# Loads and first passes of an attention and feed-forward block laid out anew

### What does this kernel compute?

```python
xn = layernorm(x)                                # x: 16 x 256 x 256
qkv = xn @ qkv_w.T + qkv_b                       # q, k, v: 16 heads of 16
q, k = q * emb, k * emb                          # emb: sines and cosines by position
attn = softmax(where(causal, q @ k.T / 4, -inf))
att = (attn @ v) @ out_w.T + out_b
Wg, Wu, Wd = LUT[codes] * scales                 # 4-bit codes, one scale for 32 of them; 2048 hidden
ffn = (gelu(xn @ Wg.T) * (xn @ Wu.T)) @ Wd.T
out = x + att + ffn
```

### What was edited?

The identity for the transposes goes second in the load queue. The weights of q and k are two loads with a semaphore each. The scales of slice 0 are loaded straight from the input, broadcast over partitions, and split on the chip for that slice alone; the load and the split of all scales, which slices 1 to 11 use, come later in the queue and in ScalarE's and GpSimd's order. VectorE's and ScalarE's first passes are in another order, the bias is scaled on GpSimd, two casts go from VectorE to ScalarE, two late GpSimd operations move behind the last tile, an unused third of the masks is no longer loaded, and two of the opening matmuls, which hold no data, are gone.

```diff
-WARM = 13
+WARM = 11
...
+        def scale_there(s):
+            if s == 0:
+                return first_scale_low, 1
+            return scale_in[s % SCALE_SLOTS], (s // SCALE_SLOTS + (s % SCALE_SLOTS != 0)) * 16
...
 # SyncE
             load_x(0)
+            sp.dma_start(idh[:, :], id_f16).then_inc(idh_in, 16)
+            sp.dma_start(wqkv_in[:, :, 0:C], qkv_wT[:, :, 0:C]).then_inc(wqk_loaded[0], 16)
             load_x(1)
+            sp.dma_start(wqkv_in[:, :, C:2 * C], qkv_wT[:, :, C:2 * C]).then_inc(wqk_loaded[1], 16)
+            sp.dma_start(qb[:, :], qkv_b).then_inc(qb_in, 16)
+            load_codes(0)
+            s0 = scales[:, 0:SW]
+            sp.dma_start(first_scale[:, :], bass.AP(s0.tensor, s0.offset, [[NW, P // 16], [0, 16], [1, SW]]))\
+                .then_inc(first_scale_in, 16)
+            sp.dma_start(wqkv_in[:, :, 2 * C:3 * C], qkv_wT[:, :, 2 * C:3 * C]).then_inc(wv_loaded, 16)
             sp.dma_start(sc[:, :], scales.rearrange("a (s n) -> (a s) n", n=SW)).then_inc(scales_in, 16)
-            sp.dma_start(wqkv_in[:, :, 0:2 * C], qkv_wT[:, :, 0:2 * C]).then_inc(wqk_loaded, 16)
-            sp.dma_start(idh[:, :], id_f16).then_inc(idh_in, 16)
-            load_codes(0)
-            sp.dma_start(qb[:, :], qkv_b).then_inc(bias_in, 16)
             sp.dma_start(emb_sb[:, :], emb).then_inc(bias_in, 16)
-            sp.dma_start(wqkv_in[:, :, 2 * C:3 * C], qkv_wT[:, :, 2 * C:3 * C]).then_inc(wv_loaded, 16)
             load_codes(1)
             sp.wait_ge(scale_split, 4)
...
-            sp.dma_start(mask_sb[:, :], masks).then_inc(const_in, 16)
+            sp.dma_start(mask_sb[:, :], masks[:, P:]).then_inc(const_in, 16)
             sp.wait_ge(scales_out, 2 * 16)
-            load_scales(0)
             load_scales(1)
             load_scales(2)
 # GpSimd
             rstd_of_x(0)
-            split_scales()
             low_of_x(1)
+            pool.wait_ge(qb_in, 16)
+            nc.gpsimd.tensor_scalar(qbs[:, :], qb[:, :], WSA, None, ALU.mult).then_inc(qb_scaled, 1)
             rstd_of_x(1)
             low_of_x(2)
             low_of_x(3)
+            split_scales()
...
...
 # low part of wo, x plus out_b: from tiles 13 and 11 of the loop to behind low_of_inter(NTILES - 1)
 # ScalarE
+            act.wait_ge(wqk_loaded[0], 16)
+            high_of_wqkv(0, wqk_high)
+            keep_xT(0, 0)
+            keep_xT(0, 1)
+            act.wait_ge(wqk_loaded[1], 16)
+            high_of_wqkv(1, wqk_high)
+            keep_xT(1, 0)
+            keep_xT(1, 1)
+            act.wait_ge(first_scale_in, 16)
+            nc.scalar.activation(first_high[:, :], first_scale[:, :], ACT.Copy, scale=CODE * WSF)\
+                .then_inc(first_scale_high, 1)
+            act.wait_ge(first_scale_high, 1)
+            nc.scalar.activation(scale[:, 0, 0, :], first_high[:, :], ACT.Copy).then_inc(first_scale_high, 1)
+            act.wait_ge(wv_loaded, 16)
+            high_of_wqkv(2, wv_high)
+            keep_xT(2, 0)
             act.wait_ge(scales_in, 16)
             nc.scalar.activation(sc_high[:, :], sc[:, :], ACT.Copy, scale=CODE * WSF).then_inc(scale_split, 1)
+            keep_xT(2, 1)
             nc.scalar.activation(sc_unit[:, :], sc[:, :], ACT.Copy, scale=CODE * WSF).then_inc(scale_split, 1)
             act.wait_ge(scale_split, 1)
             nc.scalar.activation(sc16[:, 0, :], sc_high[:, :], ACT.Copy).then_inc(scale_split, 1)
-            act.wait_ge(wqk_loaded, 16)
-            high_of_wqkv(0, wqk_high)
-            high_of_wqkv(1, wqk_high)
-            for group in range(2):
-                for part in range(2):
-                    keep_xT(group, part)
-            act.wait_ge(wv_loaded, 16)
-            high_of_wqkv(2, wv_high)
-            keep_xT(2, 0)
-            keep_xT(2, 1)
             high_of_qk(0)
             act.wait_ge(qb_scaled, 1)
             add_bias(0)
             add_bias(1)
+            act.wait_ge(const_in, 2 * 16)
+            nc.scalar.activation(tri[:, :], mask_q_sb, ACT.Copy).then_inc(tri_ready, 1)
+            nc.scalar.activation(idb[:, :], idh[:, :], ACT.Copy).then_inc(tri_ready, 1)
             high_of_qk(1)
 # VectorE
+            def low_of_first_scale():
+                dve.wait_ge(first_scale_high, 2)
+                nc.vector.scalar_tensor_tensor(out=scale[:, 0, 1, :], in0=first_scale[:, :], scalar=CODE * WSF,
+                                               in1=first_high[:, :], op0=ALU.mult, op1=ALU.subtract)\
+                    .then_inc(first_scale_low, 1)
...
             stats_of_x(0)
             moments_of_x(0)
-            stats_of_x(1)
             high_of_x(0)
             all_of_x(0)
+            low_of_x(0)
             high_of_x(1)
-            low_of_x(0)
             all_of_x(1)
             low_of_wqkv(0, wqk_high, 1, wqk_low)
+            stats_of_x(1)
             moments_of_x(1)
...
             low_of_wqkv(2, wv_high, 1, wv_low)
-            dve.wait_ge(bias_in, 2 * 16)
-            nc.vector.tensor_scalar(qbs[:, :], qb[:, :], WSA, None, ALU.mult).then_inc(qb_scaled, 1)
+            code_bits(0)
+            low_of_first_scale()
+            code_values(0)
+            dve.wait_ge(bias_in, 16)
             dve.wait_ge(qb_scaled, 1)
             rope_first(0)
-            code_bits(0)
             rope_first(1)
-            code_values(0)
             high_of_weights(0)
+            low_of_weights(0)
             low_of_first_q()
-            low_of_weights(0)
             code_bits(1)
...
-            dve.wait_ge(idh_in, 16)
-            nc.vector.tensor_copy(tri[:, :], mask_q_sb).then_inc(tri_ready, 1)
-            nc.vector.tensor_copy(idb[:, :], idh[:, :]).then_inc(tri_ready, 1)
```

More of the change, by code:

```diff
@@ L98, in build @@
         emb_sb = sb("emb_sb", [P, T], F32)
-        mask_sb = sb("mask_sb", [P, T + P], F32)
-        mask_q_sb, mask_k_sb = mask_sb[:, P:T], mask_sb[:, T:]
+        mask_sb = sb("mask_sb", [P, 2 * P], F32)
+        mask_q_sb, mask_k_sb = mask_sb[:, 0:P], mask_sb[:, P:]
         tri = sb("tri", [P, P], BF16)
@@ L125, in build @@
         scale = sb("scale", [P, SCALE_SLOTS, 2, SW], F16)
+        first_scale = sb("first_scale", [P, SW], F32)
+        first_high = sb("first_high", [P, SW], BF16)
         code = sb("code", [P, CODE_SLOTS, SW], I32)
@@ L152, in build @@
         x_in = [sem(f"x_in{b}") for b in range(NB)]
-        idh_in, idf_in, bias_in, const_in, wqk_loaded, wv_loaded, wo_loaded, scales_in, ob_in = (
-            sem("idh_in"), sem("idf_in"), sem("bias_in"), sem("const_in"), sem("wqk_loaded"), sem("wv_loaded"),
+        wqk_loaded = [sem("wq_loaded"), sem("wk_loaded")]
+        idh_in, idf_in, bias_in, const_in, wv_loaded, wo_loaded, scales_in, ob_in = (
+            sem("idh_in"), sem("idf_in"), sem("bias_in"), sem("const_in"), sem("wv_loaded"),
             sem("wo_loaded"), sem("scales_in"), sem("ob_in"))
@@ L168, in build @@
             sem("qb_scaled"))
-        scale_split = sem("scale_split")
+        qb_in = sem("qb_in")
+        scale_split, first_scale_in, first_scale_high, first_scale_low = (
+            sem("scale_split"), sem("first_scale_in"), sem("first_scale_high"), sem("first_scale_low"))
         stats_done, moments_ready, eps_added, rstd_ready, x_high, xT_ready, xT_kept = (
@@ L408, in _ @@
                     low_of_inter(n - 1)
[L409 to L419, removed]
-            low_of_inter(NTILES - 1)
+            low_of_inter(NTILES - 1)
+            pool.wait_ge(wo_high, 1)
+            nc.gpsimd.tensor_tensor(wo[:, :, 1, :], wo_in[:, :, :], wo[:, :, 0, :], ALU.subtract).then_inc(wo_low, 1)
+            pool.wait_ge(ob_in, 16)
+            for tt in range(SUB):
+                pool.wait_ge(x_low[tt], 1)
+            nc.gpsimd.tensor_tensor(xs[:, :, :], xs[:, :, :], ob[:, :].unsqueeze(1).broadcast_to([P, SUB, C]),
+                                    ALU.add).then_inc(xres_ready, 1)
             low_of_att(0)
@@ L598, in code_values @@
                 nc.vector.tensor_scalar(val[:, s % 2, :, :], top, CODE_MASK, None, ALU.bitwise_and).then_inc(val_ready, 1)
+            def low_of_first_scale():
[3 more added lines that the diff above has]
+                    .then_inc(first_scale_low, 1)
             def high_of_weights(s):
-                dve.wait_ge(scale_in[s % SCALE_SLOTS], (s // SCALE_SLOTS + 1) * 16)
+                dve.wait_ge(*scale_there(s))
                 dve.wait_ge(val_ready, s + 1)
```

### What does the profiler show before the change?

How to read it: one execution, slowest core, us unless ns; L and a number is a source line. 1 busy time by engine, 2 the same in 40 slices (tenths; PEclk the granted TensorE clock), 3 DMA queues, 4 the chain that set the end, 5 groups by cost and what they waited for, 6 DMA issues and landing times.

```text
span 123.7 us, 2259 instructions; the slowest of 8 cores (120.4 to 123.7 us)
## 1 busy us (share of the span) xinstructions
PE 108.5 (88%) x850; PEld 62.6 (51%) x850; DVE 91.3 (74%) x181; ACT 50.3 (41%) x91; POOL 40.6 (33%) x38
## 2 busy tenths in 40 slices
PE   6908999009999999999999969998999999999991
PEld 2307998003344344444444424454656556889980
DVE  5735980199997999999999999999889962203142
ACT  4058075300145233333343422397766883431220
POOL 7636504680033333333322934707000000212200
PEclk9995599965799999999999999999999999999999
DMA  3797647834468934799303792000000000000022
GB/s 96 140 303 228 169 56 144 269 138 115 115 87 168 351 103 129 155 159 303 84 0 77 121 268 58 0 0 8 5 0 0 5 0 0 5 0 0 0 78 97
DMA packets 10707, 12.47 MB, mean 101 GB/s; under 512 B 1384, under 2 KB 6440, under 8 KB 10696
## 3 DMA queue, kind: packets, MB, share of 16 engines
q1 hardware_dynamic: 10696, 12.33, 39.2%
HBM read 10.32 MB, written 1.97 MB: 99 GB/s over the span
## 4 chain that ended last, share of the span: by engine, by line
PE 67%; DMA 13%; DVE 8%; issue 7%; POOL 2%; ACT 1%; SPq 1%; DVEq 0%; POOLq 0%
PE bank L780 34%; PE bank L961 16%; DMA scale<-ws_scales 7%; PE bank L910 4%; DMA ws_scales<-sc 4%; PE bank L859 3%; PE bank L851 3%; DVE bits L588 3%; PE bank L890 3%; DMA xs<-in_x 2%; PE bank L931 2%; PE bank L915 1%; DVE W L609 1%; DVE W L603 1%; POOL sc L364 1%
## 5 line engine op out<-in xcount | busy, mean ns | idle before, releaser
L780 PE MATMUL bank<-xT,W 128*128 128x512 f16 x192 | 46.0, 393 | 6.3 <-issue 6.3
L780 PEld LDWEIGHTS bank<-xT,W 128*128 128x128 f16 x192 | 19.1, 100 | 29.0 <-issue 9.8
L384 POOL TENSOR_TENSOR W<-inter,W 128x512 f16<-128x512 f32 x16 | 19.2, 1202 | 36.2 <-ACT W L461 36.2
L961 PE MATMUL bank<-W 128*128 128x256 f16 x192 | 24.7, 273 | 0.0
L456 ACT ACTIVATE gel<-bank 128x512 f32<-128x512 f32 x16 | 9.6, 599 | 36.8 <-PE bank L780 36.8
L961 PEld LDWEIGHTS bank<-W 128*128 128x128 f16 x192 | 17.5, 98 | 4.2 <-issue 1.9
L643 DVE TENSOR_REDUCE mx<-bank 128x2 f32<-128x512 f32 (+1 forms) x24 | 15.4, 685 | 0.0
L473 ACT ACTIVATE qk_space<-bank 128x512 f32<-128x512 f32 x24 | 13.1, 597 | 4.5 <-DVE bank L670 4.5
L603 DVE TENSOR_TENSOR W<-val,scale 128x1024 f16<-128x1024 f16 x12 | 8.2, 686 | 6.6 <-DMA scale<-ws_scales 6.5
L670 DVE TENSOR_TENSOR bank<-bank,mask_sb 128x256 f32<-128x256 f32 (+1 forms) x24 | 11.1, 515 | 1.8 <-PE bank L890 1.7
L588 DVE TENSOR_SCALAR bits<-code 128x512 int32<-128x512 int32 x24 | 12.2, 549 | 0.0
(11 more groups left out here) (71 smaller groups left out, 103.2 us busy)
## 6 DMA issues: line engine op xcount, KB each, us to landing
code<-in_codes SPq DMA_DIRECT2D x12, 256.0 KB, 6.4
scale<-ws_scales SPq DMA_DIRECT2D x12, 256.0 KB, 6.9
stack<-qk_space SPq DMA_DIRECT2D x4, 256.0 KB, 7.0
ks<-stack SPq DMA_DIRECT2D x12, 64.0 KB, 2.5
qs<-stack SPq DMA_DIRECT2D x12, 64.0 KB, 2.5
xs<-in_x SPq DMA_DIRECT2D x2, 256.0 KB, 3.0
w_space<-in_qkv_wT SPq DMA_DIRECT2D x1, 512.0 KB, 7.0
out<-res SPq DMA_DIRECT2D x4, 128.0 KB, 1.7
```

Of the source, the lines that this page charges most:

```text
L384: nc.gpsimd.tensor_tensor(inter16(n, 1), inter32(n), inter16(n, 0), ALU.subtract).then_inc(inter_low, 1)
L780: last = mm(dst, lhs(a, pl), rhs(a, pr), start=start and n == 0, stop=stop and n == len(terms) - 1, skip_group_check=True)
L961: last = mm(out_sums(s4, tail), inter16(n, pl)[:, s4 // 2, (s4 % 2) * P:(s4 % 2 + 1) * P], W[:, par, pr, cols], start=n == 0 and s4 % 2 == ...
```

### How long did it take before?

| | |
|---|---|
| median of three runs | 126.11 us (124.55 to 126.26) |
| profiled execution, its own time | 125.53 us |
| its span on the slowest core | 123.7 us |
| spans of all cores | 120.4 to 123.7 us |
| TensorE busy | 108.5 us (88%) |
| VectorE busy | 91.3 us (74%) |
| ScalarE busy | 50.3 us (41%) |
| GpSimd busy | 40.6 us (33%) |
| granted TensorE clock, mean of the core | 0.945 |

### Faster or slower?

Change in run time: +4.0%.

| | before | after |
|---|---|---|
| median | 125.33 us of 4 runs (124.54 to 126.26) | 130.5 us of 4 runs (129.38 to 130.87) |
| ratio to before, 95% interval | | 1.0397 (1.0252 to 1.0542) |
| profiled execution, its own time | 125.53 us | 130.87 us |
| its span on the slowest core | 123.7 us | 129.1 us |
| spans of all cores | 120.4 to 123.7 us | 124.4 to 129.1 us |

The kernel became slower by 4.0%.

The account below looks back on a forecast made before the run. The prediction took TensorE, hardly pausing from the first gate product on, to bound the kernel. About 8 us won at its start, less about 6 for the later split of scales, leaves 2: 124.0 us, range 120.8 to 127.0.

Parts of the forecast that it names:

- start the gate products without its pause of 6.31 us: TensorE before the gate products: with slice 0 loaded and split directly, they start near 20 us instead of 28.04, about 8 us won.
- little of this would reach the end: From gate products to kernel end: the later split of all scales takes back about 6 of the 8 us, leaving 2.
- the way to the other side: Slower case: the late store pushes slice 3 to 43 us or beyond, about 129 us; slower by over 2% had 0.10.
- the scales of slice 3, issued after them, near 39: Slice 3's scales, issued after the q and k rows: near 39 us, about where its weight pass ran before, at 39.46.
- The store of the split scales near 16 us: Store of all split scales: near 16 us instead of 9.52, with the second transposes moved up by some 2 us.
- Rows of q and k at 35 to 36 us: q/k stack and its twelve row copies, behind the store of the split scales and slices 1 and 2: there at 35 to 36 us.
- the new order of the first passes: Rival, first passes: their new order and VectorE passes stretched beside GpSimd (2.6 and 2.8 us, not 0.7) cost the time; no chance given.
- slice 3 alone was the last wait: Follow-up claim before the second scores: the wait reaching the end is slice 3's scales, behind the row copies; no chance given.
- TensorE hardly pauses from the first gate product on: Tensor engine after the first gate product: hardly pauses, so the change can give an earlier start, less waits the new order adds.

### Why was the prediction wrong?

The forecast was 124.0 us, within 120.8 to 127.0; the kernel takes 130.5 us, a ratio of 1.0397 (1.0252 to 1.0542) to before. The main cause is the late split of all scales: their store to the scratch tensor, on which slices 1 to 11 hang and behind which the queue holds the store and the row copies of q and k, is issued at 18.6 us on the mean of the cores instead of 9.7. With the load and the split put back early and all else of the change kept, the kernel took 123.96 us, 1.0025 (0.9961 to 1.0089) of before; with only the load and the split moved late in the kernel before, where slice 0 waits for them too, it took 131.97 us, 1.0614 (1.0194 to 1.1035).

**What held.** The prediction said that TensorE would start the gate products without its pause of 6.31 us, near 20 instead of 28.04, some 8 us won at that point. On the mean of the cores they start at 21.2 us instead of 25.8, on the slowest cores of the two traces at 23.53 instead of 28.04: the pause is gone, and 4.5 us are won there, little more than half of the 8. For the missing part the runs show two things. The pause of 6.31 us was that of the slowest core; on six of the eight it was 3.25 to 3.84 us. Nor did it hang on slice 0's scales alone: they had come by 24.12 us, and then VectorE's pass for the low weights of slice 0 took 2.61 us beside one of GpSimd, as a line of the timeline before shows:

```profile
25.33 2.61 DVE L609 TENSOR_TENSOR W<-val,scale 128x1024 f16<-128x1024 f16 x1
```

And the direct load of slice 0's scales came late: where it was read as 16 rows instead of 8 and taken up 0.8 us earlier, the gate products started at 20.3 us on the mean instead of 21.2.

The prediction also said that little of this would reach the end, since the late split delays everything behind it, and named the way to the other side: the load of slice 3's scales beyond 43 us, past the slack of the second scores, and then about 129 us. That is what happened, and it had a chance of 0.10. Slice 3's weight pass runs at 41.9 to 45.2 us over the cores, mean 43.7, and the second scores of attention begin 4.6 us later than before on the mean (45.9 for 41.3). From there the rest takes 80.7 to 80.8 us before the change; after it, 80.2 us on five cores and 81.8 to 81.9 on three, and these three are the slowest.

**The step that failed** is the sum that put "the scales of slice 3, issued after them, near 39", and two of its terms.

- "The store of the split scales near 16 us": it was 18.2 to 19.5. The term let the copies of the second transposes, between and behind which the split stands, move up by some 2 us; the last of them started at 15.9 us on the mean instead of 16.3. The term left out that ScalarE works in order and now waits for the direct load of slice 0 first. On the slowest core it waited 3.87 us, until 14.02, then ran two passes on that load, the high part of the v weights, the copies of the transposes and the split back to back, and GpSimd's part ended at 19.45. With the direct load and its passes moved behind the split, that last copy started at 14.3 us, the 2 us earlier of the forecast, and the store went out at 16.7 on the mean, near the 16 of the forecast. Why the load was so late, 9.2 us after its issue at 4.81, is known in part: from 13 to 15 us the transfer engines stood at a busy share of 0.54 to 0.55, and the source has 8 rows. The Trainium skill (DMA: Bandwidth & Descriptors, the section on why a DMA increments its semaphore by 16) says that a transfer is spread over the largest number of engines, 16 at most, that divides the slowest dimension of its source and of its target. The trace agrees in part: with the same bytes read as 16 rows the share fell to 0.08 from 14 us on, and the load was taken up 0.8 us earlier on the mean (12.3 for 13.1). What made the rest of the 9.2 us was not tried.
- "Rows of q and k at 35 to 36 us", and slice 3 23 us after the store (16 to 39): it was 25.1 us on the mean (18.6 to 43.7). On the slowest core the store of q and k was issued at 26.82 instead of 19.65 us and took 6.30 us to land, the row copies then occupied the queue from 33.13 to 38.66, the first scores had to wait for these rows until 41.30 (before, they came at 39.46 and did not wait), and slice 3's scales, issued at 38.70, took another 6.50 us. Both terms together, 2.6 and 2.1 us, are the 4.7 us by which slice 3 missed its 39 us on the mean.

**The rivals.** That the slowdown came from the new order of the first passes, or from VectorE passes that ran beside GpSimd for 2.6 and 2.8 us instead of 0.7, falls with the run that put only the split back early: it kept the new order, had such a pass of 2.61 us on every core, and took 123.96 us. That slice 3 alone was the last wait is half right: with its load moved ahead of the store of q and k, its pass no longer waited, but the first scores then waited up to 4.9 us for the rows of q and k, and the kernel still took 129.07 us, 1.0489 (1.027 to 1.0707) of before. Two waits end close together there, and only the store ahead of both moves both.

**Where the gain went.** The prediction began with the statement that TensorE hardly pauses from the first gate product on. That held for the kernel before, with no pause above 0.2 us up to the first scores, and not for an earlier start. With the split early the gate products start at 21.6 us on the mean, 4.2 us before the old kernel's 25.8, and the second scores begin only 0.9 us earlier (40.4 for 41.3). In between TensorE stands twice for VectorE: 1.7 to 2.6 us ahead of the products on slice 1, whose low weights took 2.61 us beside GpSimd, and 1.3 to 1.8 us for a product of gate and up. Behind the second scores the change does win 0.6 us, on the cores where the clock does not fall (80.2 for 80.8): in that stretch a wait of TensorE of 0.96 us, which every core had before, is gone. Which part of the change took it away was not tried. What the direct path is worth with the split early shows when it is taken away again: 126.75 us, 1.027 (1.0095 to 1.0445) of before. Which other part of the change costs as much beside it was not tried and stays open.

### What carries over to other kernels?

A pass that is moved back to let the first product start earlier has to be priced by all that its output releases, along the queue that issues those transfers in order, up to the next place where TensorE must wait; here a later store of 8.9 us on the mean came out as 4.6 us at the second scores, against 4.6 us won at the first gate product and lost again. Before a pause is counted as a gain, read it on all cores and ask what ends the next one. When a transfer is put ahead of others, look at the engine that consumes it: an in-order engine that waits for it also holds up every pass behind it. Where two waits end close together, moving the one that ends last uncovers the other, so look for the event ahead of both.

### What did the runs show of the hardware that was not expected?

A wait of TensorE had a price of its own only on some cores. In the changed kernel the waits for the second scores were 2.21, 2.44 and 3.38 us on three cores and up to 2.02 on others. After those three the next 12 gate matmuls took 4.1 to 4.4 us instead of 2.75, and the rest of the kernel took 81.8 to 81.9 us instead of 80.2, some 1.7 us more, and these three are the slowest cores; on the slowest core the granted clock stood at 0.50, the lower level of 1.2 GHz, from 48 to 50 us. In the kernel before a wait of 2.28 us on one core was followed by no such drop, and where the direct load was moved behind the split a wait of 2.10 us on one core was, while one of 2.54 us on another was not (the granted clock stayed at 1.00). So the length of the wait alone does not tell it.

GpSimd can stretch a pass of VectorE fourfold. In the changed kernel, timeline:

```profile
23.34 2.35 POOL L383 TENSOR_TENSOR qk_space<-qk_space,emb_sb 128x1024 f32<-128x1024 f32 x1 [0.51 <-ACT qk_space L456]
...
23.48 2.75 DVE L620 TENSOR_SCALAR val<-bits 128x1024 int16<-128x1024 int16 x1
```

VectorE's pass, 0.69 us elsewhere, began 0.14 us after GpSimd's and ended 0.54 us after it. The Trainium skill (SBUF — State Buffer, Who interferes with whom) says that the two engines share a pair of ports, which a `tensor_scalar` of VectorE can take, and that whoever issues first has the pair for the whole instruction while the other is blocked; this trace agrees with its 2.75 us. VectorE had to wait for slice 1's scales behind this pass anyway, 4.68 us, so it cost nothing here. The next pass, slice 1's high weights from 30.91 us, was stretched to 2.62 us too, and TensorE's wait of 5.37 us ended behind it; what that cost at the end was not tried.
